# A third PSUM bank for the dense products; the scan's state sums move into free halves of other banks

### Which function is being tuned?

```python
xn = _layernorm(x, axis=-1)                       # x: (8, 4096, 1024)
x = x + attn(xn) + ffn(xn)

def attn(x):                                      # 16 heads, 64 wide
    q, k, v = proj(W_q), proj(W_k), proj(W_v)
    aK, aC = sigmoid(proj(Wg_K) + bg_K), sigmoid(proj(Wg_C) + bg_C)
    for each step t:                              # a scan over 4096 steps
        S_K_gated = (aK[:, None] * aK[None, :]) * S_K
        C_prev = aC[:, None] * C_QV
        k_t_C = k_t @ C_prev
        G   = aK[:, None] * G + outer(k_t, k_t_C)
        S_K = S_K_gated + outer(k_t, k_t)
        C_QV = C_prev + outer(q_t, v_t)
        o_t = q_t @ (S_K @ C_QV - G)
    return o @ W_o

def ffn(x):
    h = gelu(x @ ternary(W1).T + b1)
    return h @ ternary(W2).T + b2
```

### What was edited?

The bank pS becomes a third bank of pD, and a dense piece now waits for the piece three before it. The sum for S collects in columns 0 to 255 of pU[0], the sum for C in columns 256 to 511 of pB[1]. TensorE's wait on the semaphore s_SC moves from the state sums of step d to the first product of the next step a; s_SC is now raised by the addition that reads pU[0], and s_Gst by the last of the three additions. VectorE adds the new sums to the state in three instructions instead of two. The feed-forward part uses pD[2] where it used pS.

```diff
@@ -228,11 +228,10 @@
 
         b1_sb = sb("b1_sb", [128, 32], F32)
 
-        pD = [ps("pD0", [128, 512], F32), ps("pD1", [128, 512], F32)]
+        pD = [ps("pD%d" % i, [128, 512], F32) for i in range(3)]
         pU = [ps("pU0", [128, 512], F32), ps("pU1", [128, 512], F32)]
         pB = [ps("pB0", [128, 512], F32), ps("pB1", [128, 512], F32)]
         pT = ps("pT", [128, 512], F32)
-        pS = ps("pS", [128, 512], F32)
 
         def sum_src(s):
             if s < 32:
@@ -360,7 +359,7 @@
             kinds = [g[0] for g in groups]
             nth = {g: kinds[:n].count(g[0]) for n, g in enumerate(groups)}
             nth_end = [sum(g[0] == "l1" and g[1] <= p for g in groups) for p in range(NP)]
-            sets = [(pU[0], pU[1], pB[1]), (pT, pS, pB[0])]
+            sets = [(pU[0], pU[1], pB[1]), (pT, pD[2], pB[0])]
 
             def w1_piece(u, q, k):
                 w = W1a if u < 8 else W1b
@@ -695,9 +694,9 @@
                 def piece(u):
                     kind, cc = u[0], u[1]
                     i = dense.at[u]
-                    out = pD[i % 2]
-                    if i >= 2:
-                        b = dense.order[i - 2]
+                    out = pD[i % 3]
+                    if i >= 3:
+                        b = dense.order[i - 3]
                         if b[0] == "col":
                             e.wait_ge(s_ss, b[1] + 1)
                         else:
@@ -796,7 +795,7 @@
                     if g == 0:
                         e.wait_ge(s_X, c + 1)
                     if n > 0:
-                        e.wait_ge(s_Mm, n)
+                        e.wait_ge(s_SC, n)
                     for i in range(4):
                         for q in range(2):
                             mm = e.matmul(pU[q][:, 128 * i:128 * (i + 1)],
@@ -890,8 +889,6 @@
                                           stop=(i == 3), tile_position=(0, 64 * q),
                                           skip_group_check=True)
                     mm.then_inc(s_O, 1)
-                    if n > 0:
-                        e.wait_ge(s_SC, n)
                     e.wait_ge(q_zt[c % 2], 16 * (c // 2 + 1))
                     for i in range(4):
                         for q in range(2):
@@ -901,10 +898,10 @@
                             e.matmul(pB[0][64 * q:64 * (q + 1), 256 + 64 * i:320 + 64 * i], kt,
                                      Wn_sb[:, wn:wn + 64], start=False, stop=(i == 3),
                                      tile_position=(0, 64 * q), skip_group_check=True)
-                            e.matmul(pS[64 * q:64 * (q + 1), 64 * i:64 * (i + 1)], kt, kt,
-                                     start=(i == 0), stop=False,
+                            e.matmul(pU[0][64 * q:64 * (q + 1), 64 * i:64 * (i + 1)], kt, kt,
+                                     start=(i == 0), stop=(i == 3),
                                      tile_position=(0, 64 * q), skip_group_check=True)
-                            mm = e.matmul(pS[64 * q:64 * (q + 1), 256 + 64 * i:320 + 64 * i],
+                            mm = e.matmul(pB[1][64 * q:64 * (q + 1), 256 + 64 * i:320 + 64 * i],
                                           Zt[c % 2][:, at:at + 64], V_tm[c % 2][:, at:at + 64],
                                           start=False, stop=(i == 3),
                                           tile_position=(0, 64 * q), skip_group_check=True)
@@ -930,13 +927,15 @@
                     if n < 2:
                         if n == 0:
                             if i == 0:
+                                e.wait_ge(s_SC, NG)
+                            elif i == 1:
                                 e.wait_ge(s_Mm, NG)
-                            elif i == 2:
-                                e.wait_ge(s_Wn, NG)
+                            else:
+                                e.wait_ge(s_Gst, NG)
                         elif i == 0:
                             e.wait_ge(s_Oe, NG)
                         elif i == 1:
-                            e.wait_ge(s_SC, NG)
+                            e.wait_ge(s_ev, dense.ev[dense.order[-1]])
                         else:
                             e.wait_ge(s_Gst, NG)
                         return
@@ -1051,7 +1050,7 @@
                     if kind == "col":
                         return
                     i = dense.at[u]
-                    src = pD[i % 2]
+                    src = pD[i % 3]
                     e.wait_ge(s_dense, i + 1)
                     if kind == "f1":
                         f = cc + 16 * u[2]
@@ -1281,7 +1280,7 @@
                     at = dense.at[("col", c)]
                     e.wait_ge(s_dense, at + 1)
                     e.wait_ge(s_eaL, c + 1)
-                    e.tensor_tensor(four(SS[c % 2][:, :], 64), four(pD[at % 2][:, :], 64),
+                    e.tensor_tensor(four(SS[c % 2][:, :], 64), four(pD[at % 3][:, :], 64),
                                     EAst[c % 2][:, :].unsqueeze(2).to_broadcast([128, 8, 64]),
                                     ALU.mult).then_inc(s_ss, 1)
 
@@ -1317,17 +1316,19 @@
                     ea = EAst[c % 2][:, 4 * g:4 * g + 4].unsqueeze(2).to_broadcast([128, 4, 64])
                     er = ERst[c % 2][:, 4 * g:4 * g + 4].unsqueeze(2).to_broadcast([128, 4, 64])
                     e.wait_ge(s_ST, n + 1)
+                    e.tensor_tensor(sumst[:, 0:256], pU[0][:, 0:256], SCG[:, at:at + 256],
+                                    ALU.add).then_inc(s_SC, 1)
                     e.tensor_tensor(sumst[:, 512:768], pB[0][:, 256:512], SCG[:, at + 512:at + 768],
+                                    ALU.add)
+                    e.tensor_tensor(sumst[:, 256:512], pB[1][:, 256:512], SCG[:, at + 256:at + 512],
                                     ALU.add).then_inc(s_Gst, 1)
-                    e.tensor_tensor(sumst[:, 0:512], pS[:, :], SCG[:, at:at + 512],
-                                    ALU.add).then_inc(s_SC, 1)
                     e.wait_ge(s_ss, c + 1)
+                    e.wait_ge(s_SC, n + 1)
+                    e.tensor_tensor(SCG[:, at:at + 256], sumst[:, 0:256],
+                                    SS[c % 2][:, 256 * g:256 * (g + 1)], ALU.mult)
                     e.wait_ge(s_Gst, n + 1)
                     e.tensor_tensor(four(SCG[:, at + 512:at + 768], 64), four(sumst[:, 512:768], 64),
                                     ea, ALU.mult)
-                    e.wait_ge(s_SC, n + 1)
-                    e.tensor_tensor(SCG[:, at:at + 256], sumst[:, 0:256],
-                                    SS[c % 2][:, 256 * g:256 * (g + 1)], ALU.mult)
                     e.tensor_tensor(four(SCG[:, at + 256:at + 512], 64), four(sumst[:, 256:512], 64),
                                     er, ALU.mult).then_inc(s_st, 1)
```

### What does the profiler show before the change?

One profiled execution on the slowest core, in us unless ns is written; L12 is line 12 of the kernel. 1 busy time (PEld: TensorE's weight loads), 2 busy tenths in 40 slices (PEclk: granted clock), 3 DMA queues, 4 the chain that ended last, 5 costly groups with the idle time before them and its releaser, 6 DMA issues.

```text
span 1862.4 us, 46014 instructions; the slowest of 8 cores (1855.2 to 1862.4 us)
## 1 busy us (share of the span) xinstructions
PE 1783.2 (96%) x17360; PEld 1160.3 (62%) x17360; DVE 1222.7 (66%) x1944; ACT 922.1 (50%) x1764; POOL 91.4 (5%) x123
## 2 busy tenths in 40 slices
PE   3689999999999999999999999999999999999999
PEld 1456666666656665666566575767666676758584
DVE  1156565656688888888887547565756666666656
ACT  3256666666666666676766442423334242515060
POOL 1000000000011111111111000000000000000000
PEclk9889999999999999999999999999999999999999
DMA  9944455555467676767763742313130303030301
GB/s 166 193 149 141 134 149 148 140 143 145 134 156 179 169 187 157 178 169 179 167 162 84 218 165 83 103 35 102 35 103 35 102 30 108 24 113 24 104 11 63
DMA packets 210301, 227.62 MB, mean 122 GB/s; under 512 B 141316, under 2 KB 157860, under 8 KB 209192
## 3 DMA queue, kind: packets, MB, share of 16 engines
q1 hardware_dynamic: 198840, 196.90, 39.0%
q0 software_dynamic: 11248, 27.79, 6.6%
HBM read 157.01 MB, written 47.19 MB: 110 GB/s over the span
## 4 chain that ended last, share of the span: by engine, by line
PE 88%; another core or an unknown queue 3%; ACT 3%; DMA 2%; issue 2%; DVE 2%; SPq 0%; DVEq 0%; ACTq 0%
PE pD L745 16%; PE pD L726 11%; PE pU L1011 7%; PE pU L989 7%; PE pB L1011 6%; PE pB L989 6%; PE pD L789 5%; PE pS L1011 4%; PE pS L989 4%; PE pT L1011 3%; PE pT L989 3%; DMA Kt<-IAKp 2%; PE pD L741 2%; PE pD L775 1%
## 5 line engine op out<-in xcount | busy, mean ns | idle before, releaser
L1077 ACT ACTIVATE e_scr<-pD 128x512 f32<-128x512 f32 x128 | 76.8, 600 | 166.1 <-PE pD L745 166.1
L1289 DVE TENSOR_TENSOR M_sb<-pU,consts_s 128x512 bf16<-128x512 f32 x128 | 82.5, 686 | 109.7 <-PE pU L847 109.7
L726 PE MATMUL pD<-xn_fm,wq_sb 128*128 128x256 f16 x1024 | 123.6, 278 | 11.0 <-DMA wq_sb<-wq 4.6
L1190 ACT ACTIVATE cpx<-pU 128x512 f32<-128x512 f32 x38 | 22.7, 597 | 223.6 <-PE pU L989 216.4
L745 PE MATMUL pD<-wv_sb,xn_fm 128*128 128x512 bf16 x512 | 120.9, 379 | 9.1 <-ACT V_tm L1071 8.0
L745 PE MATMUL pD<-wgc_sb,xn_fm 128*128 128x512 bf16 x512 | 127.0, 393 | 0.0
L726 PE MATMUL pD<-xn_fm,wk_sb 128*128 128x256 f16 x1024 | 121.3, 275 | 3.3 <-DMA wk_sb<-wk 2.1
L745 PE MATMUL pD<-wgk_sb,xn_fm 128*128 128x512 bf16 x512 | 123.0, 384 | 0.0
L789 PE MATMUL pD<-wo_sb,attn 128*128 128x512 bf16 x512 | 118.3, 379 | 4.2 <-ACT V_tm L1071 2.6
L1011 PE MATMUL pB<-W2q,h_fm 128*128 128x512 fp8e4 x512 | 115.7, 379 | 0.0
L726 PEld LDWEIGHTS pD<-xn_fm,wq_sb 128*128 128x128 bf16 x1024 | 98.9, 100 | 26.6 <-issue 13.3
(11 more groups left out here) (186 smaller groups left out, 3984.5 us busy)
## 6 DMA issues: line engine op xcount, KB each, us to landing
wstage<-w SPq DMA_DIRECT2D x96, 512.0 KB, 4.3
wstage<-w SPq DMA_DIRECT2D x64, 256.0 KB, 3.3
xB_sb<-x SPq DMA_DIRECT2D x32, 512.0 KB, 5.1
y<-xB_sb SPq DMA_DIRECT2D x32, 512.0 KB, 4.4
x_sb<-x SPq DMA_DIRECT2D x31, 512.0 KB, 4.5
ypart<-out_sb SPq DMA_DIRECT2D x32, 256.0 KB, 2.4
yp_sb<-ypart SPq DMA_DIRECT2D x32, 256.0 KB, 2.6
xnpart<-xn_fm SPq DMA_DIRECT2D x14, 512.0 KB, 5.4
```

What stands on the lines that cost most here:

```text
L726: mm = e.matmul(out[:, 256 * b:256 * (b + 1)], w[:, D * k + 128 * j:D * k + 128 * (j + 1)], xn_fm[cc % 2][:, 256 * k:256 * (k + 1)], start ...
L1077: e.activation(e_scr[:, 512 * h:512 * (h + 1)], src[:, :], AF.Exp, scale=-1.0).then_inc(s_ev, 1)
L1190: e.activation(cpx[n % 2][:, :], sets[n % 2][0][:, :], AF.Copy).then_inc(s_cpx, 1)
L1289: return e.tensor_tensor(four(dst, 128), four(src[:, :], 128), mask[:, None, :].to_broadcast([128, 4, 128]), ALU.mult)
```

### How fast was the old version?

| what | value |
|---|---|
| time, median of 3 runs | 1879.48 us (1863.17 to 1881.05) |
| the profiled execution: time, span of its slowest core | 1864.07 us, 1862.4 us |
| PE busy over the span | 1783.2 us (96%) |
| DVE, ACT busy over the span | 1222.7 us (66%), 922.1 us (50%) |
| PE busy in 0 to 100 us | 55.86 us, granted clock 0.88 |
| PE busy in 100 to 500, 500 to 850, 850 to 1050 us | 384.56, 341.95, 193.56 us |
| DVE busy in the same three | 250.11, 292.78, 151.70 us |
| PE busy in 1150 to 1862 us | 708.53 us |

### What was predicted before the run?

The prediction took TensorE to bound the kernel while scan and dense pieces interleave. Bank waits of 12.9 us, less 2 us allowed for new or returning waits, gave a gain of about 11 us: 1868 us, range 1849 to 1884 us.

### What happened to the run time?

The kernel now needs 1.0% less time.

| | before | after |
|---|---|---|
| time, median of 22 runs each | 1863.59 us | 1841.62 us |
| the profiled execution: time, span | 1864.07, 1862.4 us | 1841.23, 1839.4 us |
| PE busy over the span | 1783.2 us | 1777.0 us |
| PE busy in 100 to 500, 500 to 850, 850 to 1050 us | 384.56, 341.95, 193.56 us | 389.76, 347.77, 196.34 us |
| DVE busy in the same three | 250.11, 292.78, 151.70 us | 256.55, 297.88, 155.11 us |

The ratio after to before is 0.990, with an interval of 0.987 to 0.993; the medians differ by 22.0 us. Two of the three runs that gave the 1879.48 us ahead of the prediction lay near 1880 us; over 22 runs the median of before is 1863.59 us.

A forecast was written before the change was run, and what follows sets the result against it.

The forecast's parts named there:

- TensorE sets the pace between 100 and 1050 us: Interleaved scan and dense pieces: TensorE bounds the kernel, idle for only some 30 of 950 us.
- the feed-forward stage can gain nothing: After 1150 us: TensorE is busy for 708.53 of 712 us, so nothing to gain.
- the removable part: Dense pieces on TensorE: only idle time spent waiting for a bank of pD to be read can go.
- a third bank covers nearly all of them: Dense pieces' bank waits: each 0.7 us at the longest, so handing a bank back one piece later covers nearly all.
- 12.9 us: Named waits of dense pieces for their bank: 8.0, 2.6 and 2.3 us, taken as the removable time.
- 2 us come back elsewhere: Allowance of 2 us for new waits and for waits that return at other places.
- the longer hold of the score banks: Between state sums and next step a: the shortest gap, 1.89 us, covers the additions when VectorE is idle there.
- the strongest way to the other side: VectorE reaches the additions late; step a waits 0.4 us in 63 groups, 25 us, giving about 1891 us; no separate chance.
- Its extra work: VectorE's three additions instead of two: some 0.16 us more per group, 10 us in 64 groups, off the path.
- The forecast time: Whole kernel: 1868 us, 11 us under the median of before, range 1849 to 1884 us.
- within 1%: Whole kernel: outcome of a time within 1% of before, chance 0.74.
- faster by over 1%: Whole kernel: outcome of a gain of over 1%, chance 0.17.

### Why the kernel became faster, and by twice what was forecast

**The main cause.** The kernel became 22 us faster, 1863.59 to 1841.62 us, because a dense piece on TensorE waits for its PSUM bank to be read by ScalarE one piece later. With the dense pieces back on two banks and all else of the change kept, the kernel took 1867.41 us; with three banks but the old wait, 1866.34 us; both ratios to the kernel before are 1.00. With the old wait put back for the pieces v, wo and col alone it took 1859.98 us (18.4 us of the gain gone), for all other pieces alone 1846 to 1848 us (5 to 6 us gone).

**That TensorE sets the pace between 100 and 1050 us and the feed-forward stage can gain nothing: right.** All of it was gained ahead of that stage: it began at 1081.8 us in place of 1104.8 us, and then took 753.36 us in both.

**That the removable part is the dense pieces' waits for their bank, and that a third bank covers nearly all of them: right.** The three largest rows of such waits, 8.0 us ahead of v pieces, 2.6 us ahead of wo and 2.3 us ahead of col, are gone after the change.

**That these waits are worth 12.9 us, the sum of those three rows: this is the step that failed.** The term measures 21.6 us: the distance from the start of the matmul ahead to the start of the piece's first one shrank by 9.57 us over the v pieces, 5.25 us over wo, 4.62 us over col and 2.17 us over k. The 12.9 us fell short in two ways. First, only the three largest rows of the list were added up. Waits of the same pieces stood in rows labelled "issue" (1.7 us ahead of wo), in small rows (0.6 us ahead of col, 0.3 us ahead of k), or in none, being too short for the list (0.06 us ahead of each of 14 k pieces); all idle time ahead of these pieces before was 16.6 us (8.35, 4.23, 2.90 and 1.16 us). Second, another 5.0 us (21.6 - 16.6) was in no idle time at all. A matmul of 512 columns has a bar of 0.379 us in the trace, while the next one of the same piece starts 0.216 us after it; when the next has to wait a little, the bar covers the wait. The col pieces showed 2.90 us of idle time and gained 4.62 us, the k pieces 1.16 and 2.17 us. A further kernel bears this out from the other side: when VectorE gave the bank pU[0] back 1.6 us later, the waits listed ahead of step a's first product came to 14.4 us, while its distances grew by 17.4 us.

The Trainium skill says on its page "Perfetto Trace Analysis", section "Identifying the Most-Contended Engine", that the matmul bars' busy share is a poor measure of how near TensorE is to its best, since the instructions are pipelined. This case agrees, in another form: the busy time fell by 6.2 us (1783.2 to 1777.0 us) though not one matmul was taken away. The same page, section "Optimization Strategy", reads a gap that returns all along on the engine that should be full as a possible sign of too few buffers; the wait ahead of every other chunk's second v piece, 14 times up to 0.7 us, was such a gap, and the third bank closed it.

**That 2 us come back elsewhere: about right for the banks, too little in all.** The q pieces lost 2.28 us and the last products of step d 1.45 us, 3.7 us together; of this, 1.6 us are one longer wait for a DMA near 110 us (4.29 us before, 5.85 us after). Part of the gain of col was only handed on. Before, col waited for the bank of the first q piece (start 555.62 us, 0.57 us after the matmul ahead); after, with one bank more, it passes, and the third q piece waits for that same bank:

```profile
543.54 0.38 PE L780 MATMUL pD<-R_sb,consts_s 128*128 128x512 bf16 x1
543.80 0.68 DVE L1268 TENSOR_TENSOR IRZ<-Q_fm,IRZ 128x1024 bf16<-128x1024 bf16 x1
...
544.57 1.09 ACT L1067 ACTIVATE Q_fm<-pD 128x512 bf16<-128x512 f32 x2 [3.71 <-DVE IRZ L1268]
...
545.32 1.36 PE L725 MATMUL pD<-xn_fm,wq_sb 128*128 128x256 f16 x11 [0.43 <-ACT Q_fm L1067]
```

ScalarE is idle for 3.71 us there, until VectorE has read the old Q_fm (line 1268), which ScalarE may not overwrite before. In seven chunks the wait is VectorE's, reached through ScalarE (2.7 us in all), and the third bank did not take it away.

**That the longer hold of the score banks costs nothing: right, and the strongest way to the other side did not come.** The forecast feared that VectorE comes late and step a waits 0.4 us in each of 63 groups. On the slowest core VectorE began the first addition 0.30 to 0.33 us after the start of the last state sum in every group, so it was never late, and had ended it at least 1.21 us before step a's first product. Its extra work was smaller than forecast as well, 2.3 us of busy time and not 10 us. With this addition moved 0.67 us later the kernel took 1844.5 us, and the distance ahead of step a was unchanged; only 1.6 us later did it cost, with 1856 to 1860 us.

**The forecast time, 1868 us, and its range.** The measured 1841.62 us lies 7 us below the range of 1849 to 1884 us, which was drawn wide for the spread of three runs of before and not for an error in the 12.9 us. Of the 26.4 us between forecast and measurement, 15.9 us are the starting point (a median of 1879.48 us over three runs, where 22 runs give 1863.59 us) and the other 10.5 us the gain, which measured 22.0 us and not the 11.5 us from 1879.5 to 1868 us. From the right starting point the forecast would have been near 1853 us, still 11 us too slow. The ratio of 0.990 lies on the border between the two outcomes "within 1%" (0.74) and "faster by over 1%" (0.17), and its interval of 0.987 to 0.993 covers both, so it speaks for neither chance.

The stage after the chunks began 23.0 us earlier, and the waits for banks, less what came back, are 17.9 us of that. Another 1.2 us were a single wait labelled "issue" ahead of a g piece, and 1.3 us came from matmuls inside the pieces, where the kernel before had 3.4 us with a granted clock of 0.50. About 1.9 us came in ahead of 100 us, and why stays open: on the six cores whose traces hold all matmuls the start of the stretch behind it moved by between 1.3 us to the later and 4.6 us to the earlier side. As far as the runs show, neither these nor the rest (under 1 us) have to do with the banks.

### What carries over to other kernels?

To price a wait for a buffer on TensorE, compare the distance from one matmul's start to the next across the piece's border with the same distance where nothing waits; the idle rows were a lower bound here (16.6 us for 21.6 us), and rows labelled "issue" ahead of the same pieces belong to the sum. Do this on a core whose trace holds all matmuls: with the old wait put back for all pieces but v, wo and col, core 6 shows 17202 of the 17360 and 9.7 us of "issue" idle time at 61 places of one line, core 7, which shows all, none there (100 to 1150 us). A third bank lets TensorE pass a reader that comes late for a single piece, but where the reader itself waits for something else, the wait moves one piece on. Freeing a bank by putting accumulations into unused halves of others cost nothing here, as the reader ended before the next step's first write; read that slack from the trace first (here 1.21 us in the tightest groups).

### What did the runs show of the hardware?

The bars of matmuls overlap: 0.379 us long at a distance of 0.216 us in the v and wo pieces (128x512, granted clock 0.99 to 1.00). Writing the state sums into the halves of banks whose other halves hold scores, and reading them from there, changed nothing that could be measured (ratio 1.001, 0.998 to 1.003, with two banks for the dense pieces). VectorE's addition of 256 columns took 0.42 us and that of 512 columns 0.68 us, but the next one starts 0.34 us after a short one, so that three short ones in place of a short and a long one added only 2.3 us of busy time over the whole kernel.
